# Blocked attention over an image: low position logits and shift of two head groups placed in two halves of TensorE's rows

## The chip, the cores and the metric

The kernel runs on one core of a Trainium2 chip. The time is that of the whole program on the device, in microseconds (us). TensorE (PE in the rows) multiplies; its weight loads have rows of their own (PEld). VectorE is DVE, ScalarE is ACT, GpSimd is POOL, and SP issues most of the transfers.

## The reference

Eight images of 256 channels and 96 x 96 pixels are normalised over groups of 8 channels, and attention in blocks is added to the input:

```python
q = einsum('bchw,oc->bohw', x, q_weight)          # 8 heads of 32, in 144 blocks of 8 x 8 queries
kv = einsum('bchw,oc->bohw', x, kv_weight)        # padded by 3, cut in windows of 14 x 14 keys
attn = einsum('bnqd,bnkd->bnqk', q, k) * SCALE
attn = attn + pos_embed_rel(q, height_rel, width_rel)   # one logit by key row, one by key column
attn = softmax(attn, axis=-1)
out = einsum('bnqk,bnkd->bnqd', attn, v)
return x + out
```

## The kernel before

The eight heads are two groups (`g`) of four. An image is worked off in 12 rows of blocks (`t`), and each of these in 13 steps (`s`, also `m`): a step takes one column of 8 x 8 key tiles, two tiles deep, and all queries whose windows touch it, which are those of two neighbouring blocks (of one block in the steps 0 and 12). There are 8 x 12 x 13 = 1248 steps, all with one order of work on TensorE:

- `scores`, for each group: the logits of 128 keys by up to 4 heads x 128 queries, in the PSUM bank `stb[g]`. Two matmuls (L662), one for each half of 64 keys, first write the low halves of the position logits and the negative maxima (the shift): the weights `bhot` are ones and constants, the moving data `bl` holds 32 rows of logits for group 0, 32 for group 1 and two rows of shifts, so 66 rows are read and the other group's weights are zero. Then eight matmuls (L667), a head and a half of the keys each, add query times key over 128 rows (`qs`, `ks`: three products of high and low halves, and the high position logits).
- ScalarE takes the exponential of `stb[g]` to `prob` (L823) once the eight are done (`st_done`).
- `maxima` (L650, banks `mxb`): raw scores of a later block, of which VectorE takes maxima (L967). A unit waits until VectorE has read the unit two before it.
- the tasks that `plan` puts in the step: projections of a later row of blocks (`query` L559, `keys` L577, `values` L589), position logits (`logits` L607, 64 small matmuls, in the steps 2 to 5), the transpose of maxima (L613).
- `weigh` (L685), for each group: values and ones times `prob`, in four strips of 32 columns; it waits for the exponential (`exp_done`). VectorE divides by the sums afterwards (`window`, L973 and L977), in the odd steps from 3 on.

A matmul covers a rectangle of the array, its tile, which follows from the rows and columns that it uses: 128 rows by 64 columns in `scores` and `maxima` (66 rows count as 128), 128 by 32 in `logits` and `weigh`, 128 by 128 in the projections. Two matmuls on different column halves run side by side.

Transfers on SP write `qs`, `ks`, `bl` for the next row of blocks (`load_q`, `load_b`, `load_k`, `load_shift`), after a round trip through memory.

Of the kernel before, what the change touches and what calls it, by code (L numbers as in the profile page):

```python
# [6 lines left out]
F16 = mybir.dt.float16  # L7
# [4 lines left out]
P = 128  # L12
IMGS, CH, SIDE = 8, 256, 96
HEADS, DH = 8, 32
BLOCK, HALO = 8, 3
WIN = BLOCK + 2 * HALO
NQ = BLOCK * BLOCK
NB = SIDE // BLOCK
HALVES = CH // P
GROUPS, GH = 2, 4  # L20
# [8 lines left out]
SHIFT = 16.0  # L29
# [97 lines left out]
def build(nc, x, wq, wk, wv, relr, masks_c, keyhot_c, bhot_c, ident_c, mean8_c, out):  # L127
    ctx = ExitStack()
    with ctx:
        def sb(name, shape, dt):  # L130
            return ctx.enter_context(nc.sbuf_tensor(name, shape, dt))
# [4 lines left out]
        def sem(name):  # L136
            return ctx.enter_context(nc.semaphore(name))

        ks = sb("ks", [P, HEADS, 5, SEGPX], F16)
        qs = sb("qs", [P, 2, HEADS, NB * NQ], F16)  # L140
        bl = sb("bl", [P, 2, GH, NB * NQ], F16)
# [14 lines left out]
        ostage = sb("ostage", [P, 2, HALVES, BLOCK, SIDE], F32)  # L156
        w_hl = sb("w_hl", [P, 3, 2, HALVES, CH], F16)
        r_hl = sb("r_hl", [96, 4 * BLOCK, DH], F16)
        bhot = sb("bhot", [66, GROUPS, 2, P], F16)
        masks = sb("masks", [P, 4], F32)  # L160
        ones = sb("ones", [P, DH], F32)
        ident = sb("ident", [P, P], F32)
# [21 lines left out]
        b_mem = nc.dram_tensor("b_mem", (GROUPS, P, 2, NB * NQ), F16).ap()  # L184
        k_mem = nc.dram_tensor("k_mem", (GROUPS, P, 2, SEGPX), F16).ap()
        z_mem = nc.dram_tensor("z_mem", (GROUPS, P, 2, SEGPX), F16).ap()
        s_mem = nc.dram_tensor("s_mem", (2, GROUPS, GH, 6 * NQ), F16).ap()
# [14 lines left out]
        pool_step = sem("pool_step")  # L202
        passed = sem("passed")
        passed_sp = sem("passed_sp")
        moments = sem("moments")
        averaged = sem("averaged")
        rooted = sem("rooted")
# [41 lines left out]
        def _(sp):  # L249
# [1 line left out]
                sp.dma_start(wraw[:, i, :], w.rearrange("p h c -> p (h c)")).then_inc(const_in, 16)  # L251
            sp.dma_start(rraw, relr).then_inc(const_in, 16)
            sp.dma_start(masks[:], masks_c).then_inc(const_in, 16)
            sp.dma_start(bhot[:].rearrange("p g s k -> p (g s k)"), bhot_c).then_inc(const_in, 16)
            sp.dma_start(ident[:], ident_c).then_inc(const_in, 16)
            sp.dma_start(mean8, mean8_c).then_inc(const_in, 16)
            sp.wait_ge(zeros_set, ZEROS)
# [10 lines left out]
            def head_rows(mem, k):  # L268
                return mem[:, k, :].rearrange("(h d) c -> d h c", h=GH)
# [18 lines left out]
            def load_b(par, g, n):  # L288
                sp.wait_ge(stored_b, n)
                sp.sem_inc(passed_sp, 1)  # L290
                sp.dma_start(qs[96:P, par, GH * g:GH * g + GH, :], head_rows(b_mem[g], 0)).then_inc(moved_b[g], 16)
                sp.dma_start(bl[DH * g:DH * g + DH, par], head_rows(b_mem[g], 1)).then_inc(moved_b[g], 16)

            def store_k(g, number, before):
                if before is not None:
# [32 lines left out]
            def load_shift(par, half, n):  # L328
                sp.wait_ge(stored_s, n)
                sp.sem_inc(passed_sp, 1)  # L330
                sp.dma_start(bl[64:66, par, :, 6 * NQ * half:6 * NQ * half + 6 * NQ], s_mem[half])\
                    .then_inc(moved_s, 16)

            store_z(0, PROAT["Z", 0])
# [194 lines left out]
        def _(pe):  # L529
# [121 lines left out]
                                              skip_group_check=True)  # L651
                mm.then_inc(mx_done, 1)

            def scores(t, m, g, number):
                even, odd = kpair(t)
                pe.wait_ge(exp_done, number + (HEAD - 1))
                halves = tiles_of(m)
                r0, n, c0 = halves[0][0], len(halves), NQ * halves[0][1]
                o = stb[g][:].rearrange("p (h r q) -> p h r q", h=GH, r=2)[:, :, r0:r0 + n, :]
                cols = slice(c0, c0 + NQ * n)  # L660
                for half in range(2):
                    nc.tensor.matmul(o[64 * half:64 * half + 64], bhot[:, g, m % 2, 64 * half:64 * half + 64],  # L662
                                     bl[0:66, t % 2, :, cols].rearrange("p h (r q) -> p h r q", q=NQ),
                                     start=True, stop=False, skip_group_check=True)
                for h in range(GH):
                    for half, slot in enumerate((even, odd)):
                        mm = nc.tensor.matmul(o[64 * half:64 * half + 64, h].rearrange("p r q -> p (r q)"),  # L667
                                              ks[:, GH * g + h, slot, NQ * m:NQ * m + NQ],
                                              qs[:, t % 2, GH * g + h, cols],
                                              start=False, stop=True, skip_group_check=True)  # L670
                mm.then_inc(st_done, 1)

            def weigh(t, m, g, number, window):
                pe.wait_ge(exp_done, number + (HEAD + 1))
# [31 lines left out]
            with pe.Fori(0, IMGS) as b:  # L706
                p0 = pe.snap(b * TASKS)
                s0 = pe.snap(b * (NB * STEPS))
                m0 = pe.snap(b * (NB * 2 * NB))
                w0 = pe.snap(b * (NB * WINDOWS))  # L710
                x0 = pe.snap(b * (NB + 1))
                q0 = pe.snap(b * (NB * MQ))
                b0 = pe.snap(b * (NB * MB))
                k0 = pe.snap(b * (NB * MK))
                z0 = pe.snap(b * (2 * MZ))
                h0 = pe.snap(b * (2 * NB * MS))
                for t in range(NB):
                    for s in range(TILES):
                        if s in (0, 6):
                            pe.wait_ge(moved_s, h0 + (2 * t + s // 6 + 1) * MS)  # L720
                        for g in range(GROUPS):
                            scores(t, s, g, s0 + (STEPS * t + 2 * s + g))
                        for ahead, unit in units(s, False):
                            if ahead and unit % 6 == 0 and unit < 12:
                                pe.wait_ge(moved_b[unit // 6], b0 + (t + 2) * MB)
                                pe.wait_ge(moved_k[unit // 6], k0 + (t + 2) * MK)
                                if t == NB - 1:
                                    pe.wait_ge(moved_z, z0 + 4 * MZ)
                            maxima((t + ahead) % NB, unit, m0 + (24 * t + 24 * ahead + unit))
                        for item in PLANS[t][s]:  # L730
                            task(t, item, p0 + at(t, item), at(t, item),
                                 {"x": x0 + (4 + t + (1 if t >= NB - 2 else 0)),
                                  "q": q0 + (t + 2) * MQ,
                                  "m": m0 + (24 * t + (24 if item == ("N", 0, 1) else 36))})
                        for ahead, unit in units(s, True):
                            maxima((t + ahead) % NB, unit, m0 + (24 * t + 24 * ahead + unit))
                        for g in range(GROUPS):
                            if s % 4 == 0 and g == 0:
                                first = "V" if t else "W"
                                if s == NB:  # L740
                                    done = p0 + (at(t, (first, 0, 3)) + 1)
                                else:
                                    done = p0 + (at(t - 1, (first, 1, s // 4)) + 1)
                                pe.wait_ge(proj_hi, done)
                                pe.wait_ge(proj_lo, done)
                            weigh(t, s, g, s0 + (STEPS * t + 2 * s + g), w0 + WINDOWS * t)
# [335 lines left out]
```

## Time and profile before

| | us |
|---|---|
| median of 3 runs | 6007.81 |
| lowest, highest | 5992.31, 6027.83 |
| the profiled execution, whole | 6012.71 |
| its span in the trace | 6011.1 |
| TensorE's matmul rows busy in it | 5012.2 |

The rows below are from that profiled execution. Its whole time is 1.6 us longer than its span, and 4.9 us above the median of the three runs. Matmuls are pipelined and their ends are modelled, so durations of neighbours overlap; the time that a group of matmuls takes from the stream is read between the starts of one group and the next.

### The profile page before, as it was taken

How to read it: one execution, taken by the hardware profiler on the slowest of the kernel's cores; microseconds unless marked ns; L12 is line 12 of the kernel's file. 1: busy time of each engine (PE TensorE's matmuls, PEld its weight loads, DVE VectorE, ACT ScalarE, POOL GpSimd, SP SyncE). 2: the span in 40 equal slices, each digit the busy share in tenths (PEclk: the TensorE clock that was granted, in tenths of full speed). 3: DMA queues.
4: the chain of work that ended last, by engine and by line, in shares of the span. 5: the costliest groups of instructions: out<-in, count | busy, mean ns of one | idle time of the engine just before them, and what ended most of it. 6: DMA issues, size and time to landing. Idle time of an engine off the chain costs nothing.

```text
span 6011.1 us, 296034 instructions
## 1 busy us (share of the span) xinstructions
PE 5012.2 (83%) x125589; PEld 3626.1 (60%) x125589; DVE 3668.6 (61%) x6377; ACT 2256.2 (38%) x4706; POOL 2200.8 (37%) x2548
## 2 busy tenths in 40 slices
PE   0068988889888988889888988888888898888987
PEld 0036666666666666666666666666666666666665
DVE  5736656566665666666565665656666666666665
ACT  0024433334343433344333433344334444343433
POOL 3123343333434344343433334333343434334343
PEclk9989999999999999999999999999999999999999
DMA  7844455444545445454554545454454544545444
GB/s 253 300 118 151 136 152 150 139 139 136 153 145 150 137 141 149 143 154 135 150 155 134 150 130 157 142 151 141 134 150 141 150 139 149 161 130 156 139 141 144
DMA packets 436620, 905.46 MB, mean 151 GB/s; under 512 B 67733, under 2 KB 277535, under 8 KB 435007
## 3 DMA queue, kind: packets, MB, share of 16 engines
q1 hardware_dynamic: 359391, 653.50, 36.0%
q0 software_dynamic: 75872, 232.37, 12.3%
q8 instruction: 1034, 16.94, 1.2%
q14 instruction: 323, 2.65, 0.2%
HBM read 564.44 MB, written 321.20 MB: 147 GB/s over the span
## 4 chain that ended last, share of the span: by engine, by line
PE 57%; DVE 13%; issue 13%; DMA 9%; POOL 4%; ACT 2%; SPq 1%; DVEq 0%; POOLq 0%; ACTq 0%
PE pvb L685 14%; PE stb L662 8%; PE proj L589 7%; PE proj L607 7%; PE stb L667 6%; PE mxb L650 6%; DVE rr L973 6%; PE proj L577 6%; PE proj L559 3%; DVE vt L879 3%; DMA qs<-q_mem 3%; DVE nm L967 2%; DMA k_mem<-knat 2%; DMA b_mem<-qnat 2%; POOL xs L453 1%
## 5 line engine op out<-in xcount | busy, mean ns | idle before, releaser
L823 ACT ACTIVATE prob<-stb 128x512 f32<-128x512 f32 (+1 forms) x2496 | 1283.1, 562 | 1691.9 <-PE stb L667 1691.0
L967 DVE TENSOR_REDUCE nm<-mxb 128x2 f32<-128x448 f32 x2322 | 1350.4, 617 | 568.2 <-PE mxb L650 556.5
L511 POOL TENSOR_TENSOR ostage<-osc,ostage 128x256 f32<-128x256 f32 x576 | 416.5, 732 | 2652.7 <-DVE osc L977 2651.1
L685 PE MATMUL pvb<-prob,vt 128*32 128x64 f32 (+1 forms) x27648 | 1122.0, 247 | 79.3 <-issue 79.2
L685 PE MATMUL pvb<-prob,ones 128*32 128x64 f32 (+1 forms) x27648 | 1101.7, 243 | 76.1 <-issue 75.6
L973 DVE RECIPROCAL rr<-pvb 128x256 f32<-128x256 f32 x576 | 1007.6, 1749 | 140.4 <-PE pvb L685 137.4
L667 PEld LDWEIGHTS stb<-qs,ks 128*64 128x64 f16 x19968 | 846.6, 113 | 309.4 <-issue 102.6
L667 PE MATMUL stb<-qs,ks 128*64 128x128 f16 (+1 forms) x19968 | 965.5, 219 | 67.6 <-issue 67.4
L662 PE MATMUL stb<-bl,bhot 66*64 66x512 f16 (+1 forms) x4992 | 968.6, 387 | 33.3 <-issue 31.4
L685 PEld LDWEIGHTS pvb<-prob,vt 128*32 128x32 f32 x27648 | 712.5, 113 | 313.2 <-issue 311.0
L650 PE MATMUL mxb<-ks,qs 128*64 128x256 f16 x9288 | 770.2, 278 | 129.1 <-DVE nm L967 119.2
L685 PEld LDWEIGHTS pvb<-prob,ones 128*32 128x32 f32 x27648 | 765.1, 113 | 90.9 <-issue 88.4
L607 PE MATMUL proj<-qs,r_hl 96*32 96x48 f16 x24832 | 471.9, 229 | 211.7 <-issue 149.2
L650 PEld LDWEIGHTS mxb<-ks,qs 128*64 128x64 f16 x9288 | 421.5, 111 | 258.1 <-DVE nm L967 224.3
L953 DVE SCALAR_TENSOR_TENSOR qnat<-proj,masks,qnat 128x384 f16<-128x384 f32 x388 | 239.7, 618 | 552.9 <-ACT qnat L810 552.9
L577 PE MATMUL proj<-xs,w_hl 128*128 128x448 f16 (+2 forms) x2460 | 502.6, 341 | 84.2 <-POOLq L461 56.8
L589 PE MATMUL proj<-w_hl,xs 128*128 128x256 f16 x4440 | 564.4, 277 | 2.7 <-issue 2.7
L607 PEld LDWEIGHTS proj<-qs,r_hl 96*32 96x32 f16 x24832 | 359.9, 104 | 312.2 <-issue 262.3
L559 PE MATMUL proj<-xs,w_hl 128*128 128x104 f16 (+2 forms) x4116 | 485.9, 266 | 14.6 <-issue 11.2
L589 PEld LDWEIGHTS proj<-w_hl,xs 128*128 128x128 f16 x4440 | 408.1, 99 | 118.3 <-issue 62.8
L453 POOL TENSOR_SCALAR xs<-xn 128x832 f16<-128x832 f32 (+1 forms) x216 | 471.7, 2184 | 18.9
L466 POOL DMA_DIRECT2D ostage<-in_x x392 | 215.1, 549 | 636.8 <-DMA out_x<-ostage 619.7
(68 smaller groups left out, 4170.3 us busy)
## 6 DMA issues: line engine op xcount, KB each, us to landing
ks<-k_mem SPq DMA_DIRECT2D x588, 208.0 KB, 3.5
qs<-q_mem SPq DMA_DIRECT2D x582, 192.0 KB, 5.1
k_mem<-knat SPq DMA_DIRECT2D x196, 416.0 KB, 3.3
ostage<-in_x POOLq DMA_DIRECT2D x392, 192.0 KB
q_mem<-qnat SPq DMA_DIRECT2D x196, 384.0 KB, 2.9
b_mem<-qnat SPq DMA_DIRECT2D x194, 384.0 KB, 3.2
out_x<-ostage POOLq DMA_DIRECT2D x384, 192.0 KB, 5.4
qs<-in_x SPq DMA_DIRECT2D x64, 768.0 KB, 7.1
```

Of the source, the lines that this page charges most:

```text
L453: nc.gpsimd.tensor_scalar(hi, padded, 1.0, None, ALU.mult).then_inc(pool_step, 1)
L559: mm = nc.tensor.matmul(o[:, :, c:c + c1], w_hl[:, 0, ws, h, P * g:P * g + P], xs[:, xslot(u), ms, h, :, c0 % NQ:c0 % NQ + c1], start=(n = ...
L577: mm = nc.tensor.matmul(bank[:, 0:cols], w_hl[:, 1, ws, h, P * g:P * g + P], px, start=(n == 0), stop=(n == 5))
L589: mm = nc.tensor.matmul(bank[:, CH * i:CH * i + CH], px, w_hl[:, 2, ws, h, :], start=(n == 0), stop=(n == 5))
L607: mm = nc.tensor.matmul(o, r_hl[:, which, :], q, start=(cls == 0), stop=(cls == 2 * BLOCK - 1), skip_group_check=True)
L650: mm = nc.tensor.matmul(o, qs[:, t % 2, h, NQ * m:NQ * m + NQ], tiles, start=True, stop=True, skip_group_check=True)
L662: nc.tensor.matmul(o[64 * half:64 * half + 64], bhot[:, g, m % 2, 64 * half:64 * half + 64], bl[0:66, t % 2, :, cols].rearrange("p h (r q) ...
L667: mm = nc.tensor.matmul(o[64 * half:64 * half + 64, h].rearrange("p r q -> p (r q)"), ks[:, GH * g + h, slot, NQ * m:NQ * m + NQ], qs[:, t ...
L685: mm = nc.tensor.matmul(o, v, prob[:, g, h].rearrange("p r q -> p (r q)")[:, c0:c0 + n], start=(blk == m and m % 2 == 0 and g == 0 and kin ...
L823: nc.scalar.activation(prob[:, g, :, r0:r0 + n, :], stb[g][:].rearrange("p (h r q) -> p h r q", h=GH, r=2)[:, :, r0:r0 + n, :], ACT.Exp).t ...
L967: nc.vector.tensor_reduce(nm[:, m // 6, 2 * g:2 * g + 2, m % 6], windows, axis=AX.XY, op=ALU.max, negate=True).then_inc(max_done, 1)
L973: nc.vector.reciprocal(rr[:], bank[:, 256:512]).then_inc(dve_step, 1)
```

## The change

`bhot` and `bl` are laid out anew: group 0 has its 32 rows of logits in the partitions 0 to 31 and its shift in partition 32, group 1 in 64 to 95 and 96. A matmul of the low logits reads the 33 rows of its own group, and its tile is 64 rows by 64 columns: (0, 0), (64, 0), (0, 64) or (64, 64). `scores` does both groups: first the four matmuls of low logits, then the eight heads of both groups. Its wait for `exp_done` is gone (`weigh` of the step before has already waited for more).

```diff
-                sp.dma_start(bl[DH * g:DH * g + DH, par], head_rows(b_mem[g], 1)).then_inc(moved_b[g], 16)
+                sp.dma_start(bl[64 * g:64 * g + DH, par], head_rows(b_mem[g], 1)).then_inc(moved_b[g], 16)
...
-                sp.dma_start(bl[64:66, par, :, 6 * NQ * half:6 * NQ * half + 6 * NQ], s_mem[half])\
+                sp.dma_start(bl[DH:DH + 65:64, par, :, 6 * NQ * half:6 * NQ * half + 6 * NQ], s_mem[half])\
...
-            def scores(t, m, g, number):
+            def scores(t, m):
                 even, odd = kpair(t)
-                pe.wait_ge(exp_done, number + (HEAD - 1))
+
...
                 for half in range(2):
-                    nc.tensor.matmul(o[64 * half:64 * half + 64], bhot[:, g, m % 2, 64 * half:64 * half + 64],
-                                     bl[0:66, t % 2, :, cols].rearrange("p h (r q) -> p h r q", q=NQ),
-                                     start=True, stop=False, skip_group_check=True)
...
+                    for g in range(GROUPS):
+                        nc.tensor.matmul(o[g][64 * half:64 * half + 64],
+                                         bhot[64 * g:64 * g + DH + 1, m % 2, 64 * half:64 * half + 64],
+                                         bl[64 * g:64 * g + DH + 1, t % 2, :, cols].rearrange("p h (r q) -> p h r q", q=NQ),
+                                         start=True, stop=False, skip_group_check=True)
+                for g in range(GROUPS):
+                    for h in range(GH):
+                        for half, slot in enumerate((even, odd)):
+                            mm = nc.tensor.matmul(o[g][64 * half:64 * half + 64, h].rearrange("p r q -> p (r q)"),
+                                                  ks[:, GH * g + h, slot, NQ * m:NQ * m + NQ],
+                                                  qs[:, t % 2, GH * g + h, cols],
+                                                  start=False, stop=True, skip_group_check=True)
+                    mm.then_inc(st_done, 1)
...
                         if s in (0, 6):
                             pe.wait_ge(moved_s, h0 + (2 * t + s // 6 + 1) * MS)
-                        for g in range(GROUPS):
-                            scores(t, s, g, s0 + (STEPS * t + 2 * s + g))
+                            pe.sem_inc(passed_pe, 1)
+                        scores(t, s)
```

On TensorE a step of full width stood so before, from the end of `weigh` of the step before it to the first `maxima` (a row is an instruction, its line, what it writes and reads, rows x columns written, and how often it stands there in a row):

```order
L685 MATMUL pvb<-prob,ones 32x64 x4
L662 MATMUL stb<-bl,bhot 64x512 [waits exp_done]
L662 MATMUL stb<-bl,bhot 64x512
L667 MATMUL stb<-qs,ks 64x128 x8
L662 MATMUL stb<-bl,bhot 64x512 [waits exp_done]
L662 MATMUL stb<-bl,bhot 64x512
L667 MATMUL stb<-qs,ks 64x128 x8
L642 REGISTER_ALU
L650 MATMUL mxb<-ks,qs 64x2x2x64 [waits max_done]
```

The same place now:

```order
L690 MATMUL pvb<-prob,ones 32x64 x4
L665 MATMUL stb<-bl,bhot 64x512 x4
L672 MATMUL stb<-qs,ks 64x128 x16
L643 REGISTER_ALU
L651 MATMUL mxb<-ks,qs 64x2x2x64 [waits max_done]
```

The second group's two matmuls of low logits have moved ahead of the first group's heads; the number of matmuls is the same. The step 0 of a row of blocks, of half the width, begins with the wait for the shift; before:

```order
L662 MATMUL stb<-bl,bhot 64x4x64 [waits exp_done,moved_s]
L662 MATMUL stb<-bl,bhot 64x4x64
L667 MATMUL stb<-qs,ks 64x64 x8
L662 MATMUL stb<-bl,bhot 64x4x64 [waits exp_done]
L662 MATMUL stb<-bl,bhot 64x4x64
L667 MATMUL stb<-qs,ks 64x64 x8
```

and now:

```order
L665 MATMUL stb<-bl,bhot 64x4x64 [waits moved_s]
L665 MATMUL stb<-bl,bhot 64x4x64 x3
L672 MATMUL stb<-qs,ks 64x64 x16
```

No other engine's order changes; the transfers into `bl` are as many and as large as before, to other partitions.

## Rows read from the trace of the kernel before

**Rows 1.** The page: span, busy time by engine, shares of the chain that ended last.

```profile
span 6011.1 us, 296034 instructions
...
PE 5012.2 (83%) x125589; PEld 3626.1 (60%) x125589; DVE 3668.6 (61%) x6377; ACT 2256.2 (38%) x4706; POOL 2200.8 (37%) x2548
...
PE 57%; DVE 13%; issue 13%; DMA 9%; POOL 4%; ACT 2%; SPq 1%; DVEq 0%; POOLq 0%; ACTq 0%
```

**Rows 2.** Timeline of TensorE, one full step (start us, us, engine, line, shape, count).

```profile
2999.65 0.41 PE L662 MATMUL stb<-bl,bhot 66*64 66x512 f16 x2
2999.89 0.39 PE L667 MATMUL stb<-qs,ks 128*64 128x128 f16 x8
3000.11 0.39 PE L662 MATMUL stb<-bl,bhot 66*64 66x512 f16 x2
3000.34 0.39 PE L667 MATMUL stb<-qs,ks 128*64 128x128 f16 x8
3000.56 0.60 PE L650 MATMUL mxb<-ks,qs 128*64 128x256 f16 x8
3001.09 1.48 PE L589 MATMUL proj<-w_hl,xs 128*128 128x256 f16 x12
3002.41 1.23 PE L559 MATMUL proj<-xs,w_hl 128*128 128x312 f16 x12
3003.58 0.41 PE L650 MATMUL mxb<-ks,qs 128*64 128x256 f16 x4
3003.92 0.32 PE L685 MATMUL pvb<-prob,vt 128*32 128x64 f32 x8
```

**Rows 3.** Timeline of TensorE, scores of a step of half the width.

```profile
3017.27 0.28 PE L662 MATMUL stb<-bl,bhot 66*64 66x256 f16 x2
3017.39 0.29 PE L667 MATMUL stb<-qs,ks 128*64 128x64 f16 x8
```

**Rows 4.** Groups by line and shape: the low logits (busy us, mean ns).

```profile
L662 PE MATMUL stb<-bl,bhot 66*64 66x512 f16 x4224 | 863.2, 405 | 0.0
...
L662 PE MATMUL stb<-bl,bhot 66*64 66x256 f16 x768 | 105.4, 291 | 33.3 <-issue 31.4 <-DVE qnat L926 1.9
```

**Rows 5.** Timeline of ScalarE, the exponentials of the step of rows 2.

```profile
3000.32 1.09 ACT L823 ACTIVATE prob<-stb 128x512 f32<-128x512 f32 x2 [3.01 <-PE stb L667]
```

**Rows 6.** What TensorE waited for from 500 to 6000 us (us, times, longest).

```profile
PE pvb L685 <- issue: 154.9, 109, 3.0
PE proj L607 <- issue: 141.6, 111, 3.0
PE mxb L650 <- DVE nm L967: 117.1, 163, 3.0
PE stb L667 <- issue: 65.3, 48, 3.2
PE stb L662 <- issue: 31.4, 7, 5.3
```

**Rows 7.** Timeline of TensorE, steps 2 to 5 of one row of blocks.

```profile
3030.75 0.28 PE L685 MATMUL pvb<-prob,ones 128*32 128x64 f32 x5
3033.12 0.30 PE L685 MATMUL pvb<-prob,ones 128*32 128x64 f32 x3 [2.09 <-issue]
...
3037.34 0.64 PE L662 MATMUL stb<-bl,bhot 66*64 66x512 f16 x2
3037.77 0.64 PE L667 MATMUL stb<-qs,ks 128*64 128x128 f16 x8
```

**Rows 8.** Windows, steps 2-5 and 6-12: us; PE, PEld, DVE, ACT, POOL; clock, DMA share, GB/s.

```profile
3026.29:3048.67 22.38, 18.36 (x559) 13.93 (x555) 9.74 (x15) 7.93 (x15) 14.04 (x17) 0.85 0.65 188
3048.67:3078.90 30.23, 27.75 (x621) 20.07 (x619) 20.98 (x39) 12.14 (x27) 9.26 (x11) 1.00 0.28 95
```

**Rows 9.** The page's DMA queues: packets, MB, share of 16 engines.

```profile
q8 instruction: 1034, 16.94, 1.2%
```

**Rows 10.** The chain in a step 9 (start us, us, what).

```profile
3004.70 0.36 DVE qnat L926
...
3005.45 1.76 DVE rr L973
...
3007.64 0.63 DVE nm L967
...
3008.31 0.41 PE mxb L650 x4
```

More of the change, by code:

```diff
@@ L158, in build @@
         r_hl = sb("r_hl", [96, 4 * BLOCK, DH], F16)
-        bhot = sb("bhot", [66, GROUPS, 2, P], F16)
+        bhot = sb("bhot", [P, 2, P], F16)
         masks = sb("masks", [P, 4], F32)
@@ L204, in build @@
         passed_sp = sem("passed_sp")
+        passed_pe = sem("passed_pe")
         moments = sem("moments")
@@ L253, in _ @@
             sp.dma_start(masks[:], masks_c).then_inc(const_in, 16)
-            sp.dma_start(bhot[:].rearrange("p g s k -> p (g s k)"), bhot_c).then_inc(const_in, 16)
+            sp.dma_start(bhot[:].rearrange("p s k -> p (s k)"), bhot_c).then_inc(const_in, 16)
             sp.dma_start(ident[:], ident_c).then_inc(const_in, 16)
@@ L652, in maxima @@
                 mm.then_inc(mx_done, 1)
-            def scores(t, m, g, number):
+            def scores(t, m):
                 even, odd = kpair(t)
-                pe.wait_ge(exp_done, number + (HEAD - 1))
                 halves = tiles_of(m)
                 r0, n, c0 = halves[0][0], len(halves), NQ * halves[0][1]
-                o = stb[g][:].rearrange("p (h r q) -> p h r q", h=GH, r=2)[:, :, r0:r0 + n, :]
                 cols = slice(c0, c0 + NQ * n)
+                o = [stb[g][:].rearrange("p (h r q) -> p h r q", h=GH, r=2)[:, :, r0:r0 + n, :] for g in range(GROUPS)]
@@ L661, in scores @@
                 for half in range(2):
-                    nc.tensor.matmul(o[64 * half:64 * half + 64], bhot[:, g, m % 2, 64 * half:64 * half + 64],
-                                     bl[0:66, t % 2, :, cols].rearrange("p h (r q) -> p h r q", q=NQ),
-                                     start=True, stop=False, skip_group_check=True)
[L665 to L670, printed above, removed]
@@ L671, in scores @@
-                mm.then_inc(st_done, 1)
+                    for g in range(GROUPS):
[11 more added lines that the diff above has]
+                    mm.then_inc(st_done, 1)
@@ L1051 @@
             keyhot[2 * BLOCK + c % (2 * BLOCK), slot, c // BLOCK, :, c % BLOCK] = 1
-    bhot = np.zeros((66, GROUPS, 2, 2 * BLOCK, BLOCK), np.float16)
+    bhot = np.zeros((P, 2, 2 * BLOCK, BLOCK), np.float16)
     for g in range(GROUPS):
-        bhot[64 + g, g] = SHIFT
+        bhot[64 * g + DH] = SHIFT
         for odd in range(2):
             for r in range(2 * BLOCK):
-                bhot[DH * g + r, g, odd, r, :] = 1
+                bhot[64 * g + r, odd, r, :] = 1
             for c in range(BLOCK):
-                bhot[DH * g + 2 * BLOCK + BLOCK * odd + c, g, odd, :, c] = 1
+                bhot[64 * g + 2 * BLOCK + BLOCK * odd + c, odd, :, c] = 1
     arrays = {
@@ L1069 @@
         "keyhot": keyhot.reshape(DH, -1),
-        "bhot": bhot.reshape(66, -1),
+        "bhot": bhot.reshape(P, -1),
         "ident": np.eye(P, dtype=np.float32),
```

## The prediction

> **What bounds the kernel now.** I read the page first. TensorE is busy 5012 of 6011 us and holds 57% of the chain that ended last; VectorE, the next, holds 13% [rows 1]. So the time is TensorE's stream, plus the places where it stands still. The stream is read in the timeline, from the start of one group to the start of the next, since the durations overlap [rows 2]. The scores of a full step go 2999.65 (low logits of group 0), 2999.89 (its heads), 3000.11 (low logits of group 1), 3000.34 (its heads), 3000.56 (the next line): 0.91 us, in four pieces of 0.24, 0.22, 0.23 and 0.22. A pair of low-logit matmuls on the two column halves takes the time of one: 512 columns at 2.4 GHz are 0.213 us. That is also what eight head matmuls take, four a column half, of 128 columns.
>
> Next the reader is to see what a change of tile costs, because the change adds one. The four groups above have tiles of 128 x 64 (66 rows count as 128), and hand over without loss. Eight `maxima` matmuls of 256 columns are four pairs of 0.107, so 0.43 us, but the projection after them, with tiles of 128 x 128, starts 0.53 us after they do; four of them hand over to `weigh` (128 x 32) after 0.34 instead of 0.21 [rows 2]. So each change of tile costs about 0.10 us. Twelve projections of 256 columns, 1.28 us, hand over to another projection line of the same tile after 1.32 [rows 2]: no such cost. Besides, the first pair after a change takes 0.24 where the second takes 0.23 [rows 2], so its weight load is not hidden: 0.01 to 0.02 us more. I price a change of tile at 0.115 us.
>
> Last, the places where TensorE stands still. The table of waits gives 154.9 + 141.6 + 65.3 + 31.4 = 393 us in 275 pieces ended by "issue" (nothing that the profile shows), and 117 us in 163 pieces in which `maxima` waits for VectorE's L967 [rows 6]. The first kind lies in steps 2 to 5. One such stall of 2.09 us stands inside a stream of `weigh`, right after the 64 small matmuls of a task [rows 7]. In those steps transfers hold 0.65 of the DMA engines and TensorE is busy 18.4 of 22.4 us; in steps 6 to 12 it is 0.28, and 27.8 of 30.2 [rows 8]. One queue fetches instructions, 16.94 MB of them [rows 9], some 67 bytes for each of TensorE's 2 x 125,589 [rows 1]. I take these stalls for instructions that arrive late behind the transfers. That is an inference; no row names it.
>
> **The change, part by part.** *Removed:* one round of low logits in each step, if four tiles of 64 x 64 run side by side as two of 128 x 64 do now. In a full step that is 0.22 us (0.23 and 0.22 between the starts above); in a step of half the width 0.12 [rows 3]. There are 4224 / 4 = 1056 full steps and 768 / 4 = 192 half ones [rows 4], that is 11 and 2 in each of the 96 rows of blocks. No row has two matmuls on different halves of the array's rows, so the bounds are 0 (they run one after the other) and 0.22. I take 0.22, since the nearest rows, the pairs on two column halves, overlap wholly [rows 2].
>
> *Added:* one change of tile in each step, from 64 x 64 to 128 x 64 between low logits and heads. The change into the low logits, from `weigh`, was there before. All changes that the trace shows are of the column width; rows alone (66 to 128) go free, but within one tile of 128 rows. So the bounds are 0 and 0.115, and a little above if two row halves load their weights one after the other (0.02 more by the exposure above). I take 0.115, the price of every change that is seen. The Trainium skill, "TensorEngine Tiling (Array Packing)", section "Tiling Modes", speaks against this change: it says that switching the tiling mode, not just the tile, drains the engine. The trace agrees for changes of column width, with 0.10 us each [rows 2], and shows none of row height; by rows alone the sum below could be 171 us of gain, by the rule it is 71.
>
> Net: 0.22 - 0.115 = 0.105 us a full step, and 0.12 - 0.115, nothing, a half one.
>
> *Nothing:* the wait for `exp_done` in `scores`, since `weigh` of the step before has waited for more already. The transfers are as many and as large. The first group's exponentials start later, by the second group's low logits and the change of tile: 0.24 + 0.10 + 0.24 = 0.58 us after the step's start rather than 0.46, so 0.12. Work that hides it: the two exponentials run from 3000.32 for 1.09 us [rows 5], so they end 1.76 us after the step's start, and `weigh` begins 4.27 us after it [rows 2]. A short step has less room; without any cover it would cost up to 0.12 us there.
>
> *Given back:* not every step hands its 0.105 us on. In a step 9 VectorE's work is one chain, from a query projection of step 8 over the reciprocal of 1.76 us and a maximum, to the `maxima` that TensorE waits for at 3008.31 [rows 10]; nothing in it follows from the scores of step 9, which therefore gain nothing. The 163 waits are 1.7 a row of blocks: I count step 9 always and step 7 in 0.7 of the cases. The 275 stalls by "issue" are 2.9 a row, on the four steps 2 to 5. If an instruction block arrives a fixed time after it was asked for, a faster stream only waits longer for it, and 2.9 steps lose their gain; if the delay is the transfers' alone, none do. Of 11 full steps, 1, 6, 8, 10, 11 and 0.3 of step 7 keep it (5.3), and of the other four between 1.1 and 4: 6.4 to 9.3 steps. I take 7.0, nearer to the floor, as the stalls follow the densest stretches of instructions.
>
> Sum: 96 x 7.0 x 0.105 = 71 us, against the profiled 6012.7: 5942. That execution is 4.9 us above the median of the runs, so 5938.
>
> **The rivals.** *A change of row height is free.* For it: no row shows it to cost, and 66 to 128 rows go free. Against it: all changes of tile that are seen cost the same, whichever widths they join. Then 96 x (7.0 x 0.22 + 2 x 0.12) = 171 us, 5837.
>
> *The row halves don't run side by side* (slower). The rows of before hold no such pair at all; if a column half takes only one stream at a time, the four matmuls are two rounds as now and the change of tile is pure loss: 0.115 us in each of 7.0 + 2 steps that pass it on, 96 x 9.0 x 0.115 = 99 us, 6107. It decides from the point at which the round of four takes 0.33 us instead of 0.21. Against it: column halves do overlap, and the two groups write different banks.
>
> *Net nothing.* The halves overlap in part, or a change of tile costs twice what it does elsewhere: at 0.22 us of price, or 0.11 of saving, a full step ends where it was and half steps lose up to 0.1: 6008, within 25. In the same manner "TensorE: Matmul & The Clock Gate" of the Trainium skill, section "Part 3: Packing small matmuls — row/col tiling", gives a speedup of 3.07 for four row tiles; as an estimate, at that efficiency of 0.77 the round of four takes 0.28 us and about 25 us of gain are left. No row here shows it.
>
> **How the numbers follow.** The forecast has a chance of 0.55; its own range is 6.4 to 9.3 steps by 0.085 (weight loads in a row) to 0.105 us, 52 to 94 us: 5914 to 5956. Free change of row height: 0.17, no overlap: 0.13, net nothing: 0.15. Run to run, this kernel spreads from 5992 to 6028 us, so 0.5%, 30 us, is about what a measurement can tell from no change. The forecast and the free change lie below 5978, bar a small part of the forecast whose stalls take more than I count; net nothing is mostly within: faster 0.69, same 0.18, slower 0.13. The range reaches from 5830, just past the free change, to 6010, through half of net nothing; it leaves out the no-overlap case and the upper half of net nothing.
>
> **What would show it.** In the timeline of a full step, the four low-logit matmuls start as one group, the first heads start 0.34 us after them (0.24 and the change of tile), and the line behind the scores starts 0.80 us after them instead of 0.91. 0.24 for the first means that the change is free; 0.45 to 0.56, that the halves don't overlap. In steps 2 to 5 the pieces ended by "issue" should grow from 393 us by up to 96 x 2.9 x 0.105 = 29 us, and the wait of `maxima` for L967 from 117 by some 96 x 1.7 x 0.105 = 17. I would be wrong if the stalls do something else than absorb: after one of them TensorE runs at half its clock, with 0.43 us a piece at 3037.34 where it is 0.24 elsewhere [rows 2, 7], and a few more such stretches, or fewer, weigh as much as the change itself.

## The result, and the profile after

The changed kernel takes 5987.1 us (median of 17 runs, 5962.5 to 6014.6) where the kernel before takes 6012.5 (17 runs, 5992.3 to 6028.6). The ratio of the runs is put at 0.9964, with a 95% interval of 0.9952 to 0.9975: 22 us faster (15 to 29; the two medians alone differ by 25). I had forecast 71.

On the page TensorE's busy time fell by 61 us from that in [rows 1], and "issue" and VectorE take more of the chain:

```profile
span 5995.6 us, 296026 instructions
...
PE 4951.6 (83%) x125589; PEld 3498.2 (58%) x125589; DVE 3670.1 (61%) x6377; ACT 2236.8 (37%) x4706; POOL 2198.1 (37%) x2548
...
PE 57%; DVE 15%; issue 14%; DMA 7%; POOL 3%; ACT 2%; SPq 1%; DVEq 0%; POOLq 0%; ACTq 0%
```

The timeline of TensorE in a step 9 and the step 10 behind it answers to [rows 2]. (Lines have moved: low logits L665, heads L672, `maxima` L651, projections L560, L578 and L590, `logits` L608, `weigh` L690, the transpose L614.)

```profile
2984.87 0.41 PE L665 MATMUL stb<-bl,bhot 33*64 33x512 f16 x4
2985.21 0.64 PE L672 MATMUL stb<-qs,ks 128*64 128x128 f16 x16
2985.68 0.60 PE L651 MATMUL mxb<-ks,qs 128*64 128x256 f16 x8
2986.21 1.23 PE L560 MATMUL proj<-xs,w_hl 128*128 128x416 f16 x6
2988.22 0.41 PE L651 MATMUL mxb<-ks,qs 128*64 128x256 f16 x4 [0.78 <-DVE nm L972]
...
2989.57 0.41 PE L665 MATMUL stb<-bl,bhot 33*64 33x512 f16 x4
2989.91 0.64 PE L672 MATMUL stb<-qs,ks 128*64 128x128 f16 x16
2990.38 0.60 PE L651 MATMUL mxb<-ks,qs 128*64 128x256 f16 x8
...
2993.29 0.41 PE L665 MATMUL stb<-bl,bhot 33*64 33x512 f16 x4
```

All four low-logit matmuls start as one group; the heads follow 0.34 us later and `maxima` 0.81 us after the start, where it was 0.91. In 1238 of the trace's 1248 steps the four begin within 0.01 us. So the row halves do run side by side. From the low logits to the heads it is 0.340 us in the steps 1, 10 and 11 where it was 0.240, and 0.233 in the half ones where it was 0.133 (medians): 0.100 more at either width, so this is a fixed price of the change of tile and no overlap in part. The heads of both groups then take 0.47 us, where they take 0.45 behind low logits of their own tile (in the kernel with the new order alone, further down), so the whole price is 0.12, where 0.115 was forecast. The step 10 takes 2993.29 - 2989.57 = 3.72 us, against 3.82 before:

```profile
3009.66 0.41 PE L662 MATMUL stb<-bl,bhot 66*64 66x512 f16 x2
...
3013.48 0.41 PE L662 MATMUL stb<-bl,bhot 66*64 66x512 f16 x2
```

But the waits of TensorE grew. In the table that answers to [rows 6] all rows by "issue" together are 473 us, against 444 before (with the smaller rows that are left out in both), and the wait of `maxima` for VectorE is 129 instead of 117 (17 more were forecast):

```profile
PE proj L608 <- issue: 162.3, 115, 3.6
PE pvb L690 <- issue: 155.0, 118, 3.2
PE mxb L651 <- DVE nm L972: 129.3, 161, 2.7
PE stb L672 <- issue: 75.8, 51, 2.8
...
PE stb L665 <- issue: 34.6, 10, 5.1
```

Where the time went is read from the starts of the low logits, over all 96 rows of blocks of each trace. Mean us of a step, before and after (of step 12 without the rows at whose end the loop returns):

| step | 0 | 1 | 2 | 3 | 4 | 5 | 6 |
|---|---|---|---|---|---|---|---|
| before | 2.62 | 3.86 | 6.43 | 4.40 | 5.57 | 5.02 | 4.23 |
| after | 2.60 | 3.84 | 6.55 | 4.31 | 5.59 | 4.96 | 4.28 |

| step | 7 | 8 | 9 | 10 | 11 | 12 |
|---|---|---|---|---|---|---|
| before | 5.02 | 5.48 | 4.71 | 3.82 | 3.53 | 3.03 |
| after | 5.00 | 5.47 | 4.71 | 3.72 | 3.44 | 3.04 |

Only 10 and 11 show the 0.098 us in the mean. Step 8 shows it in its median (5.30 to 5.20), but not in the mean. Steps 2 to 5 gain 0.002 us together.

What became of the work that left the steps 2 to 5 can be added up over the 96 rows of blocks. It is 4 x 96 x 0.098 = 38 us. TensorE's busy time in these steps fell by only 16 us (1622 to 1607), its pauses by "issue" grew by 22 (386 to 409), and its waits for transfers and other engines fell by 8 (46 to 38): together nothing. So about half of the saving went into longer pauses. The other half went into matmuls that took longer: in the steps 2 to 5 TensorE is at 1.2 GHz for 311 us instead of 257, and 54 us at that level can hold up to 27 us of loss. These are one execution of each kernel.

Step 1 is one that I had counted as free. Its eight `maxima` matmuls and the projection behind them, after:

```profile
3002.97 0.86 PE L651 MATMUL mxb<-ks,qs 128*64 128x256 f16 x8
3003.76 1.31 PE L578 MATMUL proj<-xs,w_hl 128*128 128x448 f16 x6
```

and before:

```profile
2964.70 0.77 PE L650 MATMUL mxb<-ks,qs 128*64 128x256 f16 x8
2965.40 1.31 PE L577 MATMUL proj<-xs,w_hl 128*128 128x448 f16 x6
```

They took 0.70 us before, where such a group takes 0.53 when it waits for nothing [rows 2], and 0.79 now. VectorE is then in one chain, from the reciprocal of the row of blocks before through four maxima (timeline of VectorE, kernel before):

```profile
2961.66 1.76 DVE L973 RECIPROCAL rr<-pvb 128x256 f32<-128x256 f32 x1
2963.45 0.49 DVE L977 TENSOR_TENSOR osc<-pvb,rr 128x128 f32<-128x128 f32 x2
2963.85 2.43 DVE L967 TENSOR_REDUCE nm<-mxb 128x2 f32<-128x448 f32 x4
```

The table of waits has no row for step 1, as the modelled ends of the matmuls cover this 0.17 us; so I had not seen it.

The granted clock fell too, in the profiled execution from the first of these lines to the second:

```profile
core 0: 6011.1 us, clock 0.966
core 0: 5995.6 us, clock 0.959
```

As the mean of 17 runs it is 0.9614 after the change, where 30 runs of the kernel before beside the first experiments have 0.9668. From the first step to the last TensorE spends 427 us at 1.2 GHz instead of 348; 82 of the 91 stretches at that level begin in the steps 2 to 5, and 96 of 108 after the change. The one at 3015 us stands behind a stall, as that of [rows 7] does.

### The profile page after: what moved, and what is told of

The parts are those of the page before. It is cut to its first block, busy times and chain, and to the rows that moved or that the text cites. A ratio compares the mean times of both kernels' runs of the same rounds, so it can differ in the third digit from the quotient of the medians.

```text
span 5995.6 us, 296026 instructions
## 1 busy us (share of the span) xinstructions
PE 4951.6 (83%) x125589; PEld 3498.2 (58%) x125589; DVE 3670.1 (61%) x6377; ACT 2236.8 (37%) x4706; POOL 2198.1 (37%) x2548
## 3 DMA queue, kind: packets, MB, share of 16 engines
q8 instruction: 1034, 16.94, 1.2%
## 4 chain that ended last, share of the span: by engine, by line
PE 57%; DVE 15%; issue 14%; DMA 7%; POOL 3%; ACT 2%; SPq 1%; DVEq 0%; POOLq 0%; ACTq 0%
PE pvb L690 14%; PE stb L672 8%; PE proj L590 7%; DVE rr L978 7%; PE proj L608 7%; PE proj L578 6%; PE mxb L651 6%; PE stb L665 5%; PE proj L560 4%; DVE nm L972 3%; DVE vt L884 3%; DMA qs<-q_mem 2%; DMA k_mem<-knat 2%; ACT qnat L788 1%; DMA bl<-b_mem 1%
## 5 line engine op out<-in xcount | busy, mean ns | idle before, releaser
L690 PE MATMUL pvb<-prob,vt 128*32 128x64 f32 (+1 forms) x27648 | 1125.6, 247 | 80.2 <-issue 80.1
L690 PE MATMUL pvb<-prob,ones 128*32 128x64 f32 (+1 forms) x27648 | 1106.6, 244 | 78.3 <-issue 78.2
L651 PE MATMUL mxb<-ks,qs 128*64 128x256 f16 x9288 | 778.2, 279 | 150.1 <-DVE nm L972 132.4
L690 PEld LDWEIGHTS pvb<-prob,vt 128*32 128x32 f32 x27648 | 714.4, 114 | 315.1 <-issue 312.6
L672 PE MATMUL stb<-qs,ks 128*64 128x128 f16 (+1 forms) x19968 | 806.0, 225 | 78.2 <-issue 78.0
L690 PEld LDWEIGHTS pvb<-prob,ones 128*32 128x32 f32 x27648 | 766.6, 113 | 92.9 <-issue 90.3
L672 PEld LDWEIGHTS stb<-qs,ks 128*64 128x64 f16 x19968 | 600.1, 114 | 368.2 <-issue 345.5
L608 PE MATMUL proj<-qs,r_hl 96*32 96x48 f16 x24832 | 476.1, 230 | 224.5 <-issue 168.5
L651 PEld LDWEIGHTS mxb<-ks,qs 128*64 128x64 f16 x9288 | 424.6, 111 | 279.8 <-DVE nm L972 240.5
L578 PE MATMUL proj<-xs,w_hl 128*128 128x448 f16 (+2 forms) x2460 | 503.4, 341 | 82.5 <-POOLq L462 56.7
L590 PE MATMUL proj<-w_hl,xs 128*128 128x256 f16 x4440 | 567.7, 278 | 1.1 <-issue 1.0
L608 PEld LDWEIGHTS proj<-qs,r_hl 96*32 96x32 f16 x24832 | 361.0, 105 | 329.8 <-issue 305.1
L665 PE MATMUL stb<-bl,bhot 33*64 33x512 f16 (+1 forms) x4992 | 514.5, 400 | 36.5 <-issue 34.6
L560 PE MATMUL proj<-xs,w_hl 128*128 128x104 f16 (+2 forms) x4116 | 489.5, 267 | 12.4 <-issue 9.1
L590 PEld LDWEIGHTS proj<-w_hl,xs 128*128 128x128 f16 x4440 | 409.3, 99 | 119.2 <-issue 62.6
```

What stands on the lines that cost most here:

```text
L560: mm = nc.tensor.matmul(o[:, :, c:c + c1], w_hl[:, 0, ws, h, P * g:P * g + P], xs[:, xslot(u), ms, h, :, c0 % NQ:c0 % NQ + c1], start=(n = ...
L578: mm = nc.tensor.matmul(bank[:, 0:cols], w_hl[:, 1, ws, h, P * g:P * g + P], px, start=(n == 0), stop=(n == 5))
L590: mm = nc.tensor.matmul(bank[:, CH * i:CH * i + CH], px, w_hl[:, 2, ws, h, :], start=(n == 0), stop=(n == 5))
L608: mm = nc.tensor.matmul(o, r_hl[:, which, :], q, start=(cls == 0), stop=(cls == 2 * BLOCK - 1), skip_group_check=True)
L651: mm = nc.tensor.matmul(o, qs[:, t % 2, h, NQ * m:NQ * m + NQ], tiles, start=True, stop=True, skip_group_check=True)
L665: nc.tensor.matmul(o[g][64 * half:64 * half + 64], bhot[64 * g:64 * g + DH + 1, m % 2, 64 * half:64 * half + 64], bl[64 * g:64 * g + DH + ...
```

## The experiments

Each ratio below is to runs of the kernel before on the same chip as the run. The chips differ: the kernel before has medians from 5982 to 6011 us on them.

Theory A: in the steps 2 to 5 TensorE goes at the pace at which blocks of instructions arrive, so less work there makes the stalls longer; elsewhere VectorE's chains take what 1, 7 and 9 save. Its rivals: B, the steps 2 to 5 keep their gain and the loss lies elsewhere; C, the clock takes it; D, the new order does.

What the stalls are, first. One of the kernel before, which ends at 3033.12 [rows 7], by the DMA queues in its stretch (packets, MB, share of 16 engines):

```profile
q1 hardware_dynamic: 156, 0.44, 44.9%
q0 software_dynamic: 35, 0.08, 8.3%
q8 instruction: 1, 0.02, 2.3%
```

One packet of the instruction queue q8 falls into it. Over the whole trace from 500 us on, TensorE has 262 pauses of over 0.6 us that end by "issue": all but one end 2.1 to 3.5 us after the last such packet began (that one 4.0), where a moment taken at random lies so in 26% of cases. After the change there are 258, all from 2.1 to 3.4 us after it. A packet is 16,384 bytes, and only one of 1011 begins less than 3.4 us after the one before it. The place of the pauses says the same. Number TensorE's rows (weight loads, matmuls and its sequencer's) from each return of the loop, in order of their starts: of the 232 such pauses behind a return, 225 stand in front of a number that leaves 102 to 106 when divided by 256, and the other 7 right behind a return (22 to 24). After the change it is 224 of 231, with 96 to 105. So these are waits for blocks of 256 instructions. The Trainium skill, "Runtime: NRT & Kernel Launch", section "Instruction fetch mechanics", says that instructions come in blocks of 16 KiB, 256 instructions, by the engine's own DMA queue, and that the cost is mostly hidden. The trace agrees with the first (16.94 MB in 1034 packets, [rows 9], and the 256 above); here the cost is not hidden, with 444 us of pauses.

**Where the gain is lost: one part of the steps each.** The new form in some steps, the old cost (two matmuls over 97 rows a group, with zero weights for the other) in the rest:

```diff
+                if m in SPLIT:
                     for half in range(2):
                         for g in range(GROUPS):
+                            low(g, half, slice(64 * g, 64 * g + DH + 1))
...
+                    if m not in SPLIT:
+                        for half in range(2):
+                            low(g, half, slice(0, 64 + DH + 1))
```

SPLIT is (2, 3, 4, 5):

> The new form of the scores (row halves side by side) stands in the steps 2 to 5 of a row of blocks alone; in the others the low logits are two matmuls over 97 rows for each group, as before in cost. Theory A, late instructions: in these steps TensorE goes at the pace at which its instructions arrive, and 0.098 us less work in a step only makes the stall longer: ratio to the kernel before 1.000, within 0.002, and the time that TensorE sits idle by 'issue' grows by up to 4 x 96 x 0.098 = 38 us. Rival B, the steps keep their gain and the loss of the changed kernel lies elsewhere: 38 us faster, 0.9937. Rival C, longer stalls lower the clock: slower than before, up to 40 us, 1.003 to 1.006, with more than the 370 us at half clock that the loop had before.

Measured: 1.0009 (0.9990 to 1.0028), clock 0.9639. A holds against B: 38 us of work less, and nothing gained. But the pauses by "issue" are 447 us, 3 more than before, where A gave up to 38. In the trace TensorE's busy time in the steps 2 to 5 is 20 us less than before instead of 38, and its waits there are 18 us more, most of them for the loads of queries (51 us instead of 38 in the table of waits). So C has a part as well, though its forecast of a slower kernel missed: the clock is 0.003 lower.

SPLIT is (1, 6, 7, 8, 9, 10, 11):

> The new form in the steps 1 and 6 to 11 alone, the old cost in 0, 12 and 2 to 5. Theory A with VectorE's chain: steps 8, 10 and 11 keep 0.098 us each, 6 keeps it where its instructions are there, 1, 7 and 9 wait for VectorE and keep nothing: 28 to 38 us faster, 0.9937 to 0.9953, at least as fast as the changed kernel (0.9964). Rival B, the gain of steps 2 to 5 is kept: then this kernel lacks it and comes out slower than the changed one. Rival C, the clock: without faster steps 2 to 5 the clock of before, and 10 us or more ahead of the changed kernel.

Measured: 0.9963 (0.9947 to 0.9979), clock 0.9677. As much as the changed kernel, though the steps 2 to 5 have the old form: what they do in the changed kernel is worth nothing, within the intervals. The gain is a little less than A gave, and the clock, though back, puts it no further ahead.

SPLIT is empty, and both groups' low logits stand in front of all heads:

> The order of the changed kernel without its tiles: in every step the low logits of both groups stand first, over 97 rows in tiles of 128 x 64, and the heads follow; no change of tile is added and no round is saved. Theory A: the order itself costs nothing, 1.000 within 0.002. Rival D, the later start of the first group's exponentials (by 0.2 us here) is what eats the gain: 20 to 40 us slower than before, 1.003 to 1.007.

Measured: 0.9994 (0.9975 to 1.0013). D, which gave 1.003 or more, is out.

SPLIT is (8, 10, 11):

> The new form in the steps 8, 10 and 11 alone, where the trace of the changed kernel shows 0.098 us less a step and neither late instructions nor VectorE to wait for. Theory A (only these three hand their gain on, and the new form elsewhere moves nothing but the stalls and the clock): 3 x 96 x 0.098 = 28 us faster than before, 0.9953, with the clock of before (0.967): as fast as the changed kernel or a little faster. Rival, steps 1, 6, 7 and 2 to 5 also handed something on in the changed kernel: slower than it, 0.997 to 0.998.

Measured: 0.9981 (0.9965 to 0.9997), clock 0.9681: 2 to 21 us faster. In its trace 10 and 11 take 3.72 and 3.44 us, but of the 28 us not all reach the end. A is too generous here. The rival's 0.997 to 0.998 fits better, by which 1, 6 and 7 handed something on in the changed kernel. The trace of the kernel with the new form in 1 and 6 to 11 speaks against that: its steps 1, 6 and 7 together take 13.12 us, and 13.10 in the kernel before (one execution each). What took the rest this run doesn't show.

**Fewer instructions in the dense steps.** Half of the position logits are left out, first in the old form:

```diff
-                for cls in range(2 * BLOCK):
+                for cls in range(BLOCK):
```

> Leaves out half of the position logits (the eight matmuls by key column of each class; 32 of the 64 matmuls in every task of L607), with the low logits in the old form. It is there to be compared with the next one. Theory A, late instructions: steps 2 to 5 each lose 64 of some 250 to 320 instructions, so beside the 4 x 0.46 us of matmuls in a row of blocks, 177 us in all, most of the 393 us of 'issue' waits go too: 0.92 to 0.94 of before. Rival, the stalls come from the transfers alone: only the 177 us go, 0.970.

Measured: 0.9630 (0.9608 to 0.9652). The time lies between the two theories, but the trace shows A's part: the steps 2 to 5 shrink from 21.4 to 17.2 us a row of blocks, 4.2 us, where only 1.84 us of matmuls left them; 1.6 us come back in 6 to 8, as `maxima` there waits longer for VectorE and for loads:

```profile
PE mxb L653 <- DVE nm L984: 164.9, 176, 6.5
...
PE mxb L653 <- DMA bl<-b_mem: 48.6, 43, 3.2
```

The same with the new form:

> The changed kernel with the same half of the position logits left out. Theory A: with the stalls mostly gone, steps 2 to 6 keep their 0.098 us as 8, 10 and 11 do: 50 to 75 us faster than the kernel with half the logits in the old form (0.987 to 0.991 of it). Rival: the gain stays at the 20 to 25 us of the full kernels (0.996 of it), since something else than late instructions takes it.

Measured: 0.9622 (0.9595 to 0.9649), so 5764.0 against 5763.7 us for the old form: no gain at all. The stalls had not gone (305 us by "issue" in the old form, 313 in the new), so the condition of my expectation was not met, and its rival's 20 to 25 us did not come either; but the clock is 0.953 where the old form has 0.964.

**Fewer transfers in the dense steps.** The six loads of queries in a row of blocks move one partition of 32, so that the queries stay those of the first rows; old form, then new:

```diff
-                    sp.dma_start(qs[DH * copy:DH * copy + DH, par, GH * g:GH * g + GH, :], head_rows(q_mem[g], k))\
+                    sp.dma_start(qs[DH * copy:DH * copy + rows, par, GH * g:GH * g + GH, :],
+                                 head_rows(q_mem[g], k)[0:rows]).then_inc(moved_q[g], 16)
```

> Leaves out 31 of 32 partitions of each of the six loads of queries in a row of blocks (1.15 MB less in steps 1 to 2; the queries stay those of the first row), with the low logits in the old form. Theory A says only that the instructions then come sooner, above all in step 2 and 3: 'issue' waits fall by a third to a half, 130 to 200 us, 0.967 to 0.978. Rival, the stalls are a matter of instruction density alone: no change, 1.000.

> The changed kernel with the same loads cut. Theory A: where stalls are gone the steps keep their gain, so it is 30 to 50 us faster than the old form with light loads (0.991 to 0.995 of it). Rival: 20 to 25 us, as in the full kernels (0.996 of it).

Measured: 0.9691 (0.9671 to 0.9711) and 0.9666 (0.9645 to 0.9687). Transfers do make the instructions late ("issue" 337 us instead of 444, 107 less where 130 to 200 were expected). The new form is 0.25% ahead, 15 us, less than either theory gave and not more than in the full kernels: its "issue" rows sum to 371 us, 34 more, and its clock is 0.969 against 0.976.

**Two matmuls of low logits instead of four.**

```diff
-                for half in range(2):
-                    for g in range(GROUPS):
...
+                for g in range(GROUPS):
+                    nc.tensor.matmul(o[g], bhot[64 * g:64 * g + DH + 1, m % 2, :],
```

> The changed kernel with two matmuls of low logits in a step instead of four: each group's 33 rows by all 128 keys, a tile of 64 x 128. The same columns stream, and the same change of tile; TensorE has 4 instructions fewer in a step (two matmuls, two weight loads). Theory A: where instructions are late, each saves about 14 ns (256 in 3.6 us is the densest that arrives): 4 to 6 steps x 4 x 14 ns x 96 = 21 to 32 us faster than the changed kernel, 0.991 to 0.993 of before. Rival: the time follows the columns and the changes of tile alone, and this kernel equals the changed one, 0.9964, or is a little slower by the weight loads of twice the width (up to 0.03 us in 1248 steps, 37 us).

Measured: 1.0060 (1.0039 to 1.0080). Both missed. A free step is even 0.017 us shorter (step 10 takes 3.70), so the wider weights cost nothing; but the stalls inside `weigh` grew from 155 to 274 us, all by "issue" from 473 to 488, and the clock is 0.957. Fewer instructions, and more stalls: this suggested A', that it matters where in the program a block of 256 begins.

**The blocks moved.** Semaphore increments in step 9, while TensorE waits for VectorE anyway (step 9 takes 4.71 us with and without them), push all that follows by 11 instructions in each further row of blocks:

```diff
+                        if s == 9:
+                            for _ in range(11):
+                                pe.sem_inc(passed_pe, 1)
```

> The changed kernel with 11 semaphore increments more on TensorE in each step 9, ahead of the last unit of maxima, where it waits 0.9 us for VectorE anyway. No work is added on the path; only the places at which the blocks of 256 instructions begin move, by 11 in each further row of blocks. Theory A' (a stall is as long as the place of a block's start in the dense steps makes it): the 'issue' waits change by 20 to 60 us in sum, either way, and the time with them. Rival: they follow the number of instructions alone, and the time is that of the changed kernel, 0.9964 within 0.002.

> The old form of the low logits with the same 11 semaphore increments in each step 9 that made the changed kernel 82 us slower. Theory A': the place of the blocks costs the old form as well, 40 to 90 us, 1.007 to 1.015. Rival, moved blocks hurt only together with the new tiles: 1.000 within 0.002.

Measured: 1.0102 (1.0082 to 1.0122) in the new form, 1.0071 (1.0045 to 1.0096) in the old. No work is added on the path, and the new form takes 82 us more than the changed kernel, the old one 43 us more than the kernel before. A' gave a change of the time, and it came, away from the increments: in the trace of the new form step 4 is 44 us longer than in the changed kernel, step 8 19 longer and step 5 12 shorter, over the 96 rows of blocks, and step 9 the same. But the sum of "issue" does not carry it, as A' had it: 483 us in the new form instead of 473 (20 to 60 were expected), and 427 instead of 444 in the old. The rows of the new form:

```profile
PE pvb L690 <- issue: 219.1, 139, 3.8
...
PE proj L608 <- issue: 137.8, 86, 3.2
```

Four increments behind the scores of every step of the kernel with two matmuls, to put its blocks back:

> The kernel with two matmuls of low logits in a step (36 us slower than before, though a step that waits for nothing is 0.02 us shorter in it than in the changed kernel), with four semaphore increments behind the scores of each step, so that its blocks of 256 instructions begin at the places of the changed kernel again. Theory A' (the place of the blocks made it slow): back to the changed kernel's time, 0.996, or up to 8 us better by the 0.02 us in steps 8, 10 and 11. Rival, the wider weight loads or something else in that form cost it: it stays slower than before, 1.004 or more (the increments only add).

Measured: 1.0297 (1.0276 to 1.0318). Inconclusive, though it lies on the rival's side: the increments themselves cost 0.25 us in a step that waits for nothing (the heads of a step 10 take 0.72 us instead of 0.47), which I had not reckoned with. The stalls inside `weigh` did fall back, from 274 to 139 us.

**Both forms at two more placements**, with 4 and 15 increments in step 9:

> The changed kernel with 4 semaphore increments a row of blocks in step 9, where TensorE waits 0.9 us for VectorE; its blocks of instructions begin 4 later in each further row. Theory A' (placement sets the stalls): anywhere from 0.99 to 1.015 of before, other than 0.9964 by more than 0.002. Rival (11 was one unlucky place): 0.996.

> The old form with the same 4 increments. Theory A'': the form's own gain in steps 8, 10 and 11 (28 us, less what the clock takes) is the same at every placement, so this comes out 0.2 to 0.5% above the new form with 4. Rival: new minus old has no fixed sign, since the placement of both weighs more than the form.

> The changed kernel with 15 increments a row in step 9 (0.77 us of the 0.9 that it waits). Theory A': again a time of its own, 0.99 to 1.02. Rival: as with 11, 1.010, since more instructions cost more.

> The old form with 15 increments a row in step 9 (its wait there is 0.8 us, so it is all but covered). Theory A'': 0.2 to 0.5% above the new form with 15. Rival: no fixed sign; with 11 the old form was 0.3% below.

Measured, with the pairs from above (ratios to the kernel before; the pair moved by 11 stands on two chips; clock, mean of the runs, the old one of the first pair from the 30 runs; all "issue" rows of TensorE from 500 to 6000 us, one profiled execution each):

| pair | old | new | new - old | clock old, new | "issue" us old, new |
|---|---|---|---|---|---|
| as changed | 1 | 0.9964 | -0.0036 | 0.9668, 0.9614 | 444, 473 |
| moved by 4 | 1.0019 | 1.0051 | +0.0032 | 0.9699, 0.9565 | 423, 470 |
| moved by 11 | 1.0071 | 1.0102 | +0.0031 | 0.9667, 0.9560 | 427, 483 |
| moved by 15 | 1.0084 | 1.0099 | +0.0015 | 0.9678, 0.9560 | 455, 515 |
| half the logits | 0.9630 | 0.9622 | -0.0008 | 0.9636, 0.9530 | 305, 313 |
| light loads | 0.9691 | 0.9666 | -0.0025 | 0.9760, 0.9690 | 337, 371 |

The intervals of single ratios are 0.0012 to 0.0027 either way, so of the moved pairs only the one by 4 is clear of them. But no moved pair shows a gain, so A'', a gain of 0.2 to 0.5% at every placement, fails: the 0.36% is not a property of the new form alone. What all six pairs share is that the clock falls by 0.005 to 0.013 and that the stalls grow by 7 to 60 us (the kernels with the old form in the steps 2 to 5 and nothing moved, one execution each, range from 393 to 444). The traces also show where the pairs part: in all six the steps 8 to 11 are 18 to 40 us shorter with the new form, over the 96 rows, and the steps 2 to 5 are equal (as changed) or 14 to 46 us longer.

One rival of A' is not excluded: that more instructions cost more. In the old form the time rises with each number, 4, 11 and 15, and 15 in the new form came out as 11 did, as that rival had it. Against it, the first 4 cost the new form 52 us (so 11 was not one unlucky place) and the last 4 nothing, and 52 instructions fewer in a row of blocks (two matmuls of low logits) made it slower. No placement that I tried beats the changed kernel, and none of the mixed forms does clearly.

## Why the prediction was wrong

Right were the steps up to the single step's net. The four matmuls run side by side; the change of tile costs 0.10 us also where only the row height changes, and not only the width as in [rows 2]. The Trainium skill, "TensorEngine Tiling (Array Packing)", section "Tiling Modes", says that a change of mode drains the engine, and the trace agrees, with these 0.10 us. A full step that waits for nothing is 0.098 us shorter (0.105 forecast), and a half one 0.01 longer (nothing forecast). The first group's later exponentials cost nothing (order alone: 0.9994). Step 9 keeps nothing.

What failed is the term "Given back": "1, 6, 8, 10, 11 and 0.3 of step 7 keep it (5.3), and of the other four between 1.1 and 4 ... I take 7.0". The 22 us that were measured are 2.3 steps of 0.098 us. In the trace two steps keep it whole, 10 and 11, and 8 in its median: 19 to 28 us, which is about what was measured. That 5987 lies in the stated range, and in the band of the rival "net nothing" (6008, within 25), is luck: neither a partial overlap nor a doubled price of the change of tile, that rival's two ways, is in the trace. (The forecast's own sum gives 5937 and not 5938.)

- *Steps 2 to 5:* the inference that they wait for instructions was right, but I counted stalls (2.9 of 4 steps) and let the rest, and a part of the stalled ones, pass the gain on. As a stretch they keep nothing: 0.002 us of 4 x 0.098, and 1.0009 where they alone have the new form. About half went into pauses, which fits that a step without a visible stall only brings the next one nearer, and half into the lower clock. By "issue" there are 28 us more in all rows and 35 in the four rows that the forecast counts (393 to 428), where it gave up to 29. And not all of those 393 us lie in the steps 2 to 5, as I had read them: the 31 us in front of the low logits stand in step 0.
- *Step 1:* VectorE's chain, a wait of 0.17 us that the table of waits does not count and that is plain in the timeline, 0.70 us for a group that takes 0.53. Of the 0.098 us the step keeps 0.02 in the mean.
- *Step 6:* its mean did not fall, as stretches at the lower clock reach into it (55 us at 1.2 GHz over the 96 rows, against 37), and a few stalls ("issue" 6.6 us against 3.1).
- *The clock*, which I named as what could go wrong and left out of the sum. Over the 30 runs of the kernel before, a run is 3.3 us longer for each 0.001 of clock that it lacks; the 0.005 that the new form lost would be some 18 us. By the same 3.3 us the clock takes 18 to 44 us from the new form in each of the six pairs, enough to turn the gain of its steps 8 to 11 into the small or negative difference that was measured. These are estimates from a correlation, they overlap with what is said of the steps 2 to 6, and why the new form lowers the clock was not isolated: it does with the new form in steps 2 to 5 alone (0.9639), and not with it in 1 and 6 to 11 (0.9677).

And one thing stood in no rival: 4 to 15 instructions that are hidden in a wait and move the blocks behind them, worth 0.2 to 0.8% in the old form alone. What stays open is how the time follows from a placement (the pauses stand at the spacing of the blocks, but their sum does not follow the time), why the clock falls, and what took part of the 28 us in the kernel with the new form in 8, 10 and 11.

## What to carry to other kernels

Count a saving only in stretches whose pace is set by the engine that saves; in a stretch that pauses for instructions, a shorter step makes a longer pause, also the steps in it that show none, and the clock can take a part. Compare the same group in several steps of the timeline, as a wait that is too short for the table shows there as 0.70 instead of 0.53. And before a gain of some 0.5% in an instruction-dense kernel is believed, move its code by a few instructions, in both versions.

## What the runs showed of the hardware

- Four matmuls of 33 rows by 64 columns, at rows 0 and 64 and both column halves, begin within 0.01 us and take the time of one: 0.24 us for 512 columns (0.34 less the change of tile), as two of 66 rows did.
- A change of tile in row height alone costs as much as one in width: 0.34 us from low logits to heads where 0.24 is the stream, and 0.23 where it is 0.13 in steps of half the width.
- Low logits with all 128 keys as weights, two matmuls, stream as fast as four with 64 (0.32 against 0.34 us up to the heads).
- TensorE's instruction stream pauses 444 us of 6011 here, its pauses of over 0.6 us in 225 of 232 cases at places that lie a multiple of 256 instructions apart, and otherwise behind a return of the loop. 4 to 15 hidden instructions a row of blocks move the time by 11 to 50 us in the old form, with no work added.
- A semaphore increment costs nothing where TensorE waits, and some 0.06 us where it streams: four of them lengthened eight heads of both groups from 0.47 to 0.72 us.
